# Messages as the weights of the combination, and sums kept transposed, in the first layer of a graph network

### Which function is being tuned?

```python
pair_emb = jnp.concatenate([node_emb[src], node_emb[dst]], axis=-1)
h = jax.nn.relu(pair_emb @ W1 + b1)
interaction = h @ W2 + b2
gate = jax.nn.sigmoid(interaction @ Wg + bg)
gated = interaction * gate
summed = jax.ops.segment_sum(gated, src, num_segments=N)
counts = jax.ops.segment_sum(jnp.ones((src.shape[0],), dtype=gated.dtype), src, num_segments=N)
pooled = summed / jnp.maximum(counts, 1.0)[:, None]
```

### What was edited?

The combination swaps its operands: the messages (65 columns, the last a one for the count) become the weights and the one-hot matrix of 128 columns is what moves through. The product comes out transposed, 65 partitions by 128 nodes, and is added into `sums_t` in that form. It goes to two PSUM banks in turn instead of one. The four additions of a group are done two groups later instead of one, placed between VectorE's other operations. The source part's table is read from `edge_sums` itself, so the stage that copied it to `a_tab` is gone. The transpose of the next indices moves from the second group of a chunk to the third. A new stage behind the loop transposes `sums_t` back. The matmuls that spread the source numbers (24 rows of weights) and that put in the bias (3 rows) stay as they are.

```diff
-        a_tab = sb(w0, "a_tab", [P, K, D])
...
-                step(dve.tensor_copy(a_tab[:, :, :], edge_sums[:, :, 0:D]))
-                step(dve.memset(edge_sums[:, :, :], 0.0))
-
+        sums_t = sb(w0, "sums_t", [D + 1, K, P])
...
-            inter_ps, comb_ps, value_ps = [bank[3], bank[4]], bank[5], bank[6]
+            inter_ps, comb_ps, value_ps = [bank[3], bank[4]], [bank[5], bank[6]], bank[7][:, P:P + TS]
...
-                                         rhs=a_tab[:, bass.ds(ks[u], 1), :].rearrange("p k f -> p (k f)"),
+                                         rhs=edge_sums[:, bass.ds(ks[u], 1), 0:D].rearrange("p k f -> p (k f)"),
...
                 def combine(j, g):
                     hold(pe, s_msg, j * (2 * NG) + 2 * (g + 1))
-                    if g or since(j, 1):
-                        hold(pe, s_acc, j * NG + g)
+                    if g >= 2 or since(j, 1):
+                        hold(pe, s_acc, j * (GRP * NG) + GRP * (g - 1))
                     for u in range(GRP):
-                        last = pe.matmul(comb_ps[:, u * (D + 1):(u + 1) * (D + 1)], lhsT=to_src[g % 2][:, u, :],
-                                         rhs=msg[g % 2][:, u, :], start=True, stop=True)
+                        last = pe.matmul(comb_ps[g % 2][0:D + 1, u * P:(u + 1) * P], lhsT=msg[g % 2][:, u, :],
+                                         rhs=to_src[g % 2][:, u, :], start=True, stop=True)
                     last.then_inc(s_c, 1)
...
-                        if g == 1 and not (isinstance(j, int) and j + 2 >= NCS):
+                        if g == 2 and not (isinstance(j, int) and j + 2 >= NCS):
                             turn_values(j + 2, (r + 2) % RING)
...
-                def accumulate(j, g, ks):
-                    dve.wait_ge(s_c, j * NG + (g + 1))
-                    for u in range(GRP):
-                        sums = edge_sums[:, bass.ds(ks[u], 1), :].rearrange("p k f -> p (k f)")
-                        step(dve.tensor_tensor(sums, sums, comb_ps[:, u * (D + 1):(u + 1) * (D + 1)], ALU.add))
-                    dve.sem_inc(s_acc, 1)
+                def accumulate(j, g, u, ks):
+                    if u == 0:
+                        dve.wait_ge(s_c, j * NG + (g + 1))
+                    if g or u or since(j, 1):
+                        dve.wait_ge(s_acc, j * (GRP * NG) + (g * GRP + u))
+                    sums = sums_t[:, bass.ds(ks[u], 1), :].rearrange("p k f -> p (k f)")
+                    dve.tensor_tensor(sums, sums, comb_ps[g % 2][0:D + 1, u * P:(u + 1) * P], ALU.add)\
+                        .then_inc(s_acc, 1)
...
+                        if done:
+                            accumulate(jd, gd, 0, kd)
                         if not past_end(j, g, 1):
                             add(j1, r1, n1, g1)
+                        if done:
+                            accumulate(jd, gd, 1, kd)
+                        if g == 2 and more:
+                            dve.wait_ge(s_vt, j + 3)
                         to_sources(j, r, g)
...
+                        if done:
+                            accumulate(jd, gd, 2, kd)
                         message(j, g)
...
+                        if done:
+                            accumulate(jd, gd, 3, kd)
...
+                for q in range(K // PER):
+                    if q >= 2:
+                        pe.wait_ge(s_c, q - 1)
+                    for u in range(PER):
+                        last = pe.transpose(bank[q % 2][:, u * (D + 1):(u + 1) * (D + 1)], sums_t[:, q * PER + u, :],
+                                            ident[0:D + 1, 0:D + 1])
+                    last.then_inc(s_t, 1)
...
+                    dve.tensor_copy(edge_sums[:, q * PER:(q + 1) * PER, :].rearrange("p k f -> p (k f)"),
+                                    bank[q % 2][:, 0:PER * (D + 1)]).then_inc(s_c, 1)
```

More of the change, by code:

```diff
@@ L1112, in turn_values @@
                         hold(pe, s_idx, j)
+                    if since(j, 2):
+                        hold(pe, s_msg, (j - 2) * (2 * NG) + 4)
                     pe.transpose(value_ps[:, 0:TS], V[r][0][:, :], ident[0:TS, 0:TS]).then_inc(s_vt, 1)
@@ L1226, in _ @@
                 step(dve.tensor_copy(rows_b[:, :], ident[0:TS, 0:TS]))
+                step(dve.memset(sums_t[:, :, :], 0.0))
                 step(dve.tensor_scalar(one_ps, one_ps, 1.0, None, ALU.add))
@@ L1240, in indices @@
                     dve.wait_ge(s_vt, j + 1)
-                    step(floor_div(dve, idx[r][:, :], value_ps[:, 0:TS], BK))
-                    dve.scalar_tensor_tensor(loc[r][:, :], idx[r][:, :], -float(BK), value_ps[:, 0:TS],
+                    step(floor_div(dve, idx[r][:, :], value_ps, BK))
+                    dve.scalar_tensor_tensor(loc[r][:, :], idx[r][:, :], -float(BK), value_ps,
                                              ALU.mult, ALU.add).then_inc(s_idx, 1)
@@ L1289, in body @@
                 def body(j, r, n):
-                    step.chunk(j, 4 + GRP * NG)
+                    step.chunk(j, 4)
                     more = not (isinstance(j, int) and j + 2 >= NCS)
@@ L1294, in body @@
                         j2, r2, n2, g2 = ahead(j, r, n, g, 2)
+                        done = g >= 2 or since(j, 1)
+                        jd, gd = (j, g - 2) if g >= 2 else (j - 1, NG + g - 2)
                         if not past_end(j, g, 2):
                             from_sources(j2, g2)
+                        if done and g % 2 == 0:
+                            ks = blocks_of("dve", j, g - 2, 2)
+                        kd = ks[g % 2 * GRP:(g % 2 + 1) * GRP] if done else None
+                        if done:
+                            accumulate(jd, gd, 0, kd)
                         if not past_end(j, g, 1):
                             add(j1, r1, n1, g1)
+                        if done:
+                            accumulate(jd, gd, 1, kd)
+                        if g == 2 and more:
+                            dve.wait_ge(s_vt, j + 3)
                         to_sources(j, r, g)
-                        if g % 2 == 0:
-                            ks = blocks_of("dve", j, g - 1, 2) if g or since(j, 1) else [None] * GRP + list(
-                                blocks_of("dve", j, g, 1))
+                        if done:
+                            accumulate(jd, gd, 2, kd)
                         message(j, g)
[L1304 to L1310, removed]
+                        if done:
+                            accumulate(jd, gd, 3, kd)
                         if g == 0 and more:
@@ L1319, in _ @@
                 step.end_loop(NCS)
-                accumulate(NCS - 1, NG - 1, blocks_of("dve", NCS - 1, NG - 1, 1))
+                ks = blocks_of("dve", NCS - 1, NG - 2, 2)
+                for g in range(NG - 2, NG):
+                    for u in range(GRP):
+                        accumulate(NCS - 1, g, u, ks[(g - (NG - 2)) * GRP:(g - (NG - 2) + 1) * GRP])
+        with phase() as c:
+            PER = 7
+            s_t, s_c = sem("sums_turned"), sem("sums_copied")
+            block = c.enter_context(nc.Block())
+            @block.tensor
+            def _(pe):
+                for q in range(K // PER):
[5 more added lines that the diff above has]
+                    last.then_inc(s_t, 1)
+            @block.vector
+            def _(dve):
+                for q in range(K // PER):
+                    dve.wait_ge(s_t, q + 1)
+                    dve.tensor_copy(edge_sums[:, q * PER:(q + 1) * PER, :].rearrange("p k f -> p (k f)"),
+                                    bank[q % 2][:, 0:PER * (D + 1)]).then_inc(s_c, 1)
         w0.close()
```

### What does the profiler show before the change?

The page is one execution under the profiler, slowest core; times in us unless marked ns, Lnnn a source line. Parts: engine busy times, 40 slices in busy tenths (PEclk is TensorE's granted clock), DMA queues, the critical chain, the costliest instruction groups (busy, mean ns, idle before and its releaser), DMA issues. The chain is left out here.

```text
span 26184.2 us, 188185 instructions
## 1 busy us (share of the span) xinstructions
PE 8554.2 (33%) x43851; PEld 6797.2 (26%) x43902; DVE 11427.0 (44%) x16747; ACT 4182.4 (16%) x5305; POOL 16569.7 (63%) x17374
## 2 busy tenths in 40 slices
PE   2899899999999200000000000000000025000000
PEld 2777777777777200000000000000000002000000
DVE  3888844444444555555422222232222244222223
ACT  0000011111111233333111111111111123111111
POOL 2122255555555677777677777777777754777776
PEclk9999955555555555555555555555555558555555
DMA  5000011111111333333222222212222236222221
GB/s 203 1 1 1 1 23 22 21 21 22 21 21 21 83 106 106 107 107 107 60 54 54 53 54 54 53 43 54 54 53 54 54 108 262 54 54 54 54 54 43
DMA packets 860110, 1555.71 MB, mean 59 GB/s; under 512 B 472618, under 2 KB 496814, under 8 KB 841234
## 3 DMA queue, kind: packets, MB, share of 16 engines
q0 software_dynamic: 586720, 661.37, 14.3%
q10 hardware_dynamic: 81025, 530.68, 4.9%
q1 hardware_dynamic: 192049, 360.70, 3.9%
HBM read 782.37 MB, written 769.18 MB: 59 GB/s over the span
## 5 line engine op out<-in xcount | busy, mean ns | idle before, releaser
L1100 POOL DMA_INDIRECT G<-tabB_d,idx x3240 | 3083.7, 952 | 2199.2 <-DVE loc L1242 1241.3
L1414 POOL DMA_INDIRECT c2e_G<-tabH_d,c2e_idx x3125 | 2979.7, 954 | 971.4 <-issue 952.9
L1414 POOL DMA_INDIRECT c1e_G<-tabH_d,c1e_idx x3125 | 2979.6, 953 | 971.2 <-issue 952.9
L1414 POOL DMA_INDIRECT e_G<-tabG_d,e_idx x3125 | 2974.2, 952 | 966.3 <-issue 952.8
L1414 POOL DMA_INDIRECT e_G<-y_d,e_idx x3125 | 2957.1, 946 | 990.1 <-issue 952.0
L1557 PE MATMUL psum<-ident,fin_c 128*128 128x128 f32 x4 | 1.5, 487 | 8126.5 <-PEq L169 8126.5
L1557 PE MATMUL psum<-ident,fin 128*128 128x128 f32 x4 | 1.5, 486 | 7954.6 <-PEq L169 7954.6
L1557 PEld LDWEIGHTS psum<-ident,fin_c 128*128 128x128 f32 x4 | 1.0, 312 | 8126.8 <-issue 8126.8
L1557 PEld LDWEIGHTS psum<-ident,fin 128*128 128x128 f32 x4 | 1.0, 310 | 7955.3 <-issue 7955.3
L881 POOL DMA_INDIRECT sorted_d<-s_rows,target x375 | 580.9, 1549 | 2150.7 <-DVE target L991 1502.5
L1130 PE MATMUL psum<-a_tab,from_src 128*128 x6480 | 1594.3, 428 | 1.0 <-DVE from_src L1247 1.0
(11 more groups left out here) (504 smaller groups left out, 22019.8 us busy)
## 6 DMA issues: line engine op xcount, KB each, us to landing
state_d<-e_rows ACTq DMA_DIRECT2D x250, 825.0 KB, 3.7
y_d<-yb SPq DMA_DIRECT2D x98, 2048.0 KB, 6.3
state_d<-c1e_rows ACTq DMA_DIRECT2D x125, 825.0 KB, 3.7
state_d<-c2e_rows ACTq DMA_DIRECT2D x125, 825.0 KB, 3.7
firstrows_d<-zeros ACTq DMA_DIRECT2D x32, 3125.0 KB, 16.6
e_Br<-firstrows_d SPq DMA_DIRECT2D x125, 800.0 KB, 4.4
G<-tabB_d,idx POOLq DMA_INDIRECT x3240, 2.4
e_G<-tabG_d,e_idx POOLq DMA_INDIRECT x3125, 2.6
```

What stands on the lines that cost most here:

```text
L1100: pool.indirect_dma_start(out=G[r][:, t, :], out_offset=None, in_=tabB_d, in_offset=bass.IndirectOffsetOnAxis(ap=idx[r][:, t:t + 1], axis= ...
L1414: pool.indirect_dma_start(out=G[r][:, t, :], out_offset=None, in_=table, in_offset=bass.IndirectOffsetOnAxis(ap=idx[r][:, t:t + 1], axis=0))\
```

### How fast was the old version?

| what | value |
|---|---|
| time, median of 3 runs | 26184.83 us (26183.88 to 26187.16) |
| the profiled execution's own time | 26185.87 us |
| its span | 26184.2 us |
| PE (TensorE matmul) busy | 8554.2 us, 33% |
| PEld (TensorE weight load) busy | 6797.2 us, 26% |
| DVE (VectorE) busy | 11427.0 us, 44% |
| ACT (ScalarE) busy | 4182.4 us, 16% |
| POOL (GpSimd) busy | 16569.7 us, 63% |
| mean granted TensorE clock | 0.572 of full speed |

### What did the forecast say?

TensorE bound the gather stage; with its clock lifted, GpSimd would bind at 30.6 us a chunk. 26185 - 1180 + 25 = 25030 us, plus 20 us for fill, gave 25050 us, range 24930 to 26200 us.

### What happened to the run time?

The kernel now needs 4.6% less time.

The changed kernel takes 24989.14 us (median of 8 runs, 24984.47 to 24998.7) against 26184.01 us for the kernel before, measured beside it: ratio 0.9544, 95% interval 0.9533 to 0.9554, 1195 us less. The profiled execution's span is 24991.1 us.

A forecast was written before the change was run, and what follows sets the result against it.

The forecast's parts named there:

- The swap is neutral at an unchanged clock: Gather stage's combining matmuls: at the same clock the swap is nearly neutral, about 26165 us in all with the small savings.
- The wait of the index transpose: Gather stage: transposing the next indices a group later saves a 0.32 us wait, 43 us over 135 chunks.
- The clock rises, slightly likelier than not: Gather stage: nearly doubling the columns streamed through all 128 rows lifts TensorE's clock from half to full, slightly likelier than not.
- the case of an unchanged clock: Gather stage stays at half clock: about 26165 us for the kernel, included in the predicted range.
- GpSimd binds next: Gather stage after the clock rise: 1.24 us a gather, 29.9 us a chunk, 30.6 with handovers, 4130 us for the stage.
- handovers: Gather stage: allowance on top of GpSimd's gathers, raising a chunk from 29.9 to 30.6 us.
- fill: Whole kernel: an allowance of 20 us on top of the summed 25030 us.
- closing and setting up: Closing transposes and clearing the larger sums: cost some 25 us more than the dropped table copy saves.
- VectorE, put at about 4 us a group: Gather stage: VectorE needs about 4 us a group and stays below the limit.
- At full clock TensorE needs 4.7 us a group: Gather stage: combining, bias and spreading matmuls take about half, leaving TensorE 4.7 us a group, 28 us a chunk.
- The sum for the stage: Gather stage with the clock lifted to full: 4130 us instead of about 5310 us, entered as 1180 us less.
- The way to slower: Gather stage: weight loads and matmuls overlap less, 63 more columns cost 0.4 us a group at half clock, 26500 us; slower 0.13.

### Why was the prediction right in its time, and where it was off?

The main cause first. Before, TensorE set the pace of the gather stage, 39.4 us a chunk, at a granted clock of 0.50 although it was busy 99% of the time. Moving 128 instead of 65 columns through the array in the combination lifts the clock for part of the time (0.78 on average), TensorE catches up with the gathers, and a chunk takes the 30.17 us that GpSimd needs for 24 of them. Shown by four runs: with the operand swap alone the kernel took 25466.66 us at a clock of 0.66; with the messages merely padded to 128 columns 25546.07 us at 0.65; with everything but the swap 26100.21 us at 0.50; with the swap but 65 moving columns the clock stayed at 0.50 (25448.27 us, since the combination is shorter there). The predicted 25050 us lie 61 us above the measured 24989.14 us.

- *The swap is neutral at an unchanged clock.* Right: at half clock the combination takes 1.97 us a group either way. The wait of the index transpose had been put at 43 us as the only gain at that clock; with everything but the swap the kernel took 73 us less, so the new order was sized too low there.
- *The clock rises, slightly likelier than not.* It rose, and by the moving columns, as the argument had it: the longest dense stretch carries nearly twice as many of them. But the rows could not decide it, nothing said that twice would be enough, and the range took in the case of an unchanged clock. That this step held was in good part luck. That the columns have to pass all 128 rows was not tested.
- *GpSimd binds next, 30.6 us a chunk, 4130 us for the stage.* Right, and a little high: 30.17 us measured, and with four gathers of 24 taken out the kernel took 24330.15 us, 659 us less. The 0.7 us a chunk that had been added for handovers did not come; 24 gathers at 1.257 us are the 30.17 us. The stage gained 1207.5 us by the start of its last combination, where 1160 us had been forecast (1180 less 20 for fill); some 14 us of that go back to closing and setting up, where 25 had been forecast. VectorE, put at about 4 us a group, was busy for 3.2 us (2264.60 us of 3600) and is not the limit.
- *At full clock TensorE needs 4.7 us a group.* Wrong: 3.56 us. Nor does the sum come out: halving only the combining, bias and spreading matmuls, as it says, leaves 5.0 us of the 6.45 us that a group takes at half clock (a sum from the timeline before), 30 us a chunk, which would have tied with the gathers. This step rested on the sorting stage's rows, where the clock is recorded as 1.00 and a matmul instruction takes 1360.1/6250 = 0.22 us; from this the prediction took it that the load of 128 weight columns has one price at either clock. With a clock that is really full, eight such instructions take 1.10 us instead of 1.97 us. The 1.00 shown for the sorting stage is not what TensorE ran at; see below.
- *The sum for the stage took the clock as simply full.* It is not: it goes up and down within some tens of us, since TensorE at full clock runs out of gathered rows and waits. This error and the one of 4.7 us pull opposite ways, and neither reached the time: at 4.7 us a group TensorE stays below the gathers, and on the chip it keeps up with them at a mean clock of 0.78. That it does so was luck; with the swap alone, at a mean of 0.66, it does not (34.4 us a chunk).
- *Not seen at all:* how much the new order matters once the clock can rise. It is worth 73 us at the lower clock, but the swap without it gains 707 us instead of 1195 us on the kernel before (25466.66 and 24989.14 us). The prediction let GpSimd set the pace without asking what VectorE's order does to TensorE at the full clock. With the index transpose alone put back the kernel gained 1187 us, so it lies in the other parts: sums two groups late, two banks, their placing between VectorE's other operations, and the copy dropped ahead of the loop. Which of these it is stays open.
- *The way to slower* (63 more columns cost 0.4 us a group) did not come: loads and matmuls overlap. At half clock the combination took 0.94 us with both operands of 65 columns, 1.76 to 1.77 us with either one of 128, and 1.86 us with both of 128.

### What carries over to other kernels?

A busy TensorE at a granted clock of 0.50 is worth a question: can the same product be written so that more columns move through the array, even at the price of useless ones? Padding the messages with ones cost little at the lower clock (1.86 instead of 1.77 us a group), because the weight load was already about as long, and won 627 us. This is one kernel; how many columns another one needs has to be tried. And once an engine gets faster, look at the order of the others' work again: the reordering that was worth 73 us before it was worth some 480 us after.

### What did the runs show of the hardware?

**Being busy is not what lifts the clock.** With no gap at all (3600.00 of 3600.00 us) the clock stayed at 0.50, 1.2 GHz, while with 63 more moving columns in eight of the 32 instructions of a group it rose to 1.00, 2.4 GHz, for 27.6 us at a time on average. The Trainium skill's page "TensorE: Matmul & The Clock Gate", section "Part 1: The HAM clock gate", says that the throttled state is the default and that activity releases it, by how busy the array has been. The trace agrees in that the stage starts at 0.50 (up to 3340 us) and that falls follow waits; the busy share of the profile, however, does not tell which kernel gets the full clock: at 99 to 100% it stayed at 0.50 for the whole stage, at 90% it had 0.78.

**A clock of 1.00 at the start of the span is not to be trusted.** Between the sorting and the gather stage VectorE copies out the results of float32 matmuls of 512 columns each. The timeline and, in a fence of its own, windows of the kernel after:

```profile
3256.00 0.68 DVE L1022 TENSOR_SCALAR k_row<-psum 1x512 int32<-1x512 f32 x1 [1.96 <-PE psum L1013]
3257.70 0.68 DVE L1022 TENSOR_SCALAR k_row<-psum 1x512 int32<-1x512 f32 x1 [1.03 <-PE psum L1013]
3259.41 0.68 DVE L1022 TENSOR_SCALAR k_row<-psum 1x512 int32<-1x512 f32 x1 [1.03 <-PE psum L1013]
3260.49 0.68 DVE L1022 TENSOR_SCALAR k_row<-psum 1x512 int32<-1x512 f32 x1 [0.40 <-PE psum L1013]
3261.35 0.68 DVE L1022 TENSOR_SCALAR k_row<-psum 1x512 int32<-1x512 f32 x1 [0.18 <-PE psum L1013]
```

```profile
3255.00:3259.00 4.00, 4.00 (x6) 0.44 (x5) 1.36 (x2) 0.00 (x0) 0.00 (x0) 1.00 0.00 0
...
3261.00:3263.00 2.00, 1.53 (x5) 0.17 (x4) 1.57 (x4) 0.00 (x0) 0.00 (x0) 1.00 0.00 0
...
3266.00:3267.00 1.00, 0.00 (x0) 0.00 (x0) 0.00 (x0) 0.00 (x0) 0.00 (x0) 0.76 0.14 37
```

The copies come 1.70 us apart, then 1.08, then 0.86 us: the matmuls double their speed near 3259 us while the windows say 1.00 on both sides. The trace explains it: its first clock entry is a 1.00 that starts at 3259.7 us, and where there is no entry, as in all of the span ahead of it, a window shows 1.00. With the sorting matmuls' 0.22 us an instruction, which is the gather stage's distance at 0.50, this says that the sorting stage ran at the lower clock, too. The means over the span, 0.572 and 0.620, count those 3259 us as 1.00 and are too high for the same reason. Check a 1.00 that stands ahead of any change of the clock against the distance of two matmuls of known shape.

**Weight loads follow the clock.** Eight loads with their matmuls of 64 moving columns are 0.22 us apart at 0.50 ((1.97 - 0.43)/7) and 0.12 us at 1.00 ((1.10 - 0.27)/7). The loads by themselves take 1.78 us for eight at 0.50 and 0.97 us at 1.00. The same page of the Trainium skill, section "LDWEIGHTS (loading the stationary operand)", gives a load as its columns divided by 1.2 GHz. By that, an estimate for 128 columns is 107 ns, near the distance at full clock; at 0.50 this trace shows twice that.
